# Layer 3 attention: scores of four images in 32-column matmuls, and a running sum carried by VectorE over alternately reversed token tiles

## Time and profile before

| what | value |
|---|---|
| time, median of 3 | 7589.85 us (7588.45 to 7601.01) |
| profiled execution | 7595.41 us, its span 7593.6 us |
| TensorE matmuls (PE), busy | 5500.5 us (72%) |
| VectorE (DVE), busy | 5163.7 us (68%) |
| GpSimd (POOL), busy | 3936.8 us (52%) |
| ScalarE (ACT), busy | 3675.9 us (48%) |
| mean granted TensorE clock | 0.836 |

### The profile page before, as it was taken

How to read it: one execution, slowest core, us unless ns; L and a number is a source line. 1 busy time by engine, 2 the same in 40 slices (tenths; PEclk the granted TensorE clock), 3 DMA queues, 4 the chain that set the end, 5 groups by cost and what they waited for, 6 DMA issues and landing times. The chain is left out here.

```text
span 7593.6 us, 69121 instructions
## 1 busy us (share of the span) xinstructions
PE 5500.5 (72%) x18310; PEld 2334.8 (31%) x18374; DVE 5163.7 (68%) x4617; ACT 3675.9 (48%) x6085; POOL 3936.8 (52%) x2088
## 2 busy tenths in 40 slices
PE   6566666666576566666666588778889998888789
PEld 2111122111121111121111144344443444343368
DVE  7999978999969999789999654555551114343311
ACT  5655655656556566565665444452115432222330
POOL 4988936988819889558998222003450003333200
PEclk8777878778787777788777788889999999999975
DMA  4777736777727777547777300000000000000014
GB/s 143 173 178 185 175 91 179 173 186 181 176 90 173 186 180 174 138 128 183 184 173 182 105 1 1 6 0 7 0 13 0 0 0 0 0 0 0 14 59 152
DMA packets 222518, 757.24 MB, mean 100 GB/s; under 512 B 32880, under 2 KB 33008, under 8 KB 219120
## 3 DMA queue, kind: packets, MB, share of 16 engines
q1 hardware_dynamic: 222192, 753.66, 39.1%
HBM read 634.00 MB, written 67.11 MB: 92 GB/s over the span
## 5 line engine op out<-in xcount | busy, mean ns | idle before, releaser
L853 POOL TENSOR_TENSOR l_R<-l_R 128x1024 f32<-128x1024 f32 x1024 | 2387.7, 2351 | 403.8 <-ACT l_AB L610 198.6
L966 DVE TENSOR_TENSOR_SCAN l_PS<-l_PS,l_HL,l_R 128x1024 f32<-128x1024 f32 x896 | 2107.8, 2352 | 226.2 <-ACT l_PS L676 104.1
L368 PE MATMUL l_PS<-l_S,l_SEL 96*128 96x512 bf16 x2048 | 793.8, 478 | 1416.2 <-ACT l_HL L689 1256.2
L676 ACT ACTIVATE l_PS<-l_PS,l_A 128x512 f32<-128x512 f32 x2048 | 1266.8, 657 | 892.5 <-PE l_PS L368 892.4
L972 DVE TENSOR_TENSOR l_R<-l_PS,l_R 128x1024 f32<-128x1024 f32 x896 | 1097.2, 1225 | 30.9
L368 PEld LDWEIGHTS l_PS<-l_S,l_SEL 96*128 96x128 bf16 x2048 | 139.8, 104 | 2222.6 <-ACT l_HL L689 1951.2
L1970 POOL TENSOR_TENSOR l3a_H<-l3a_SQ 128x512 f32<-128x512 f32 x128 | 175.6, 1372 | 1019.8 <-DVE l3a_SQ L2042 1019.8
L339 PE MATMUL l_PS<-l_R,l_W 128*128 128x512 f32 x1024 | 588.8, 705 | 49.9 <-ACT l_HI L660 48.3
L398 PE MATMUL l_PS<-l_R,l_W 128*32 128x512 f32 x4096 | 606.8, 719 | 20.0 <-DVE l_R L972 20.0
L1659 POOL TENSOR_TENSOR l2f_H<-l2f_PR 128x512 f32<-128x512 f32 x128 | 161.7, 1263 | 713.5 <-DVE l2f_PR L1742 707.8
L689 ACT COPY l_HL<-l_PS 128x1 f32<-128x1 f32 x896 | 144.2, 161 | 504.7 <-DVE l_R L972 503.8
(11 more groups left out here) (337 smaller groups left out, 9679.0 us busy)
## 6 DMA issues: line engine op xcount, KB each, us to landing
l_R<-l_du SPq DMA_DIRECT2D x1024, 512.0 KB, 6.3
l_du<-l_R SPq DMA_DIRECT2D x64, 512.0 KB, 2.8
l_R<-l_u SPq DMA_DIRECT2D x56, 512.0 KB, 9.8
l_R<-xT SPq DMA_DIRECT2D x8, 2048.0 KB, 8.4
l_S<-l_HI SPq DMA_DIRECT2D x256, 64.0 KB, 2.3
l_S<-l_MID SPq DMA_DIRECT2D x256, 64.0 KB, 5.4
l_S<-l_LO SPq DMA_DIRECT2D x256, 64.0 KB, 5.9
l_u<-l_R SPq DMA_DIRECT2D x32, 512.0 KB, 9.0
```

The lines of the kernel that those rows point to most:

```text
L368: nc.tensor.matmul(PS[:, 2 * (n % 2) + h, :], SEL[0:96, r * P:(r + 1) * P], S[:, k % 2, q, h * CH:(h + 1) * CH], start=True, stop=True).th ...
L676: ins = nc.scalar.activation(bank, bank, ACT.Exp, scale=A[:, k * NG + g:k * NG + g + 1])
L853: nc.gpsimd.tensor_tensor(DBU[n % BRING], DUB[n % DRING], BB[k % 2], ALU.mult).then_inc(dbu_up, 1)
L966: nc.vector.tensor_tensor_scan(to[:, ::turn], h[:, ::turn], DBU[n % BRING][:, ::turn], HL[:, k * NG + g:k * NG + g + 1], ALU.mult, ALU.add ...
```

```diff
-                for u in range(NU):
-                    b, h = divmod(u, HD)
-                    pe.wait_ge(k_up, j * NU + u + 1)
-                    nc.tensor.matmul(PS[:, u % 2, :], w("k", h * P, P), XN[:, bass.ds(b * TOK + j * CH, CH)],
-                                     start=True, stop=True).then_inc(k_mm, 1)
-                    if u >= 1:
-                        score(u - 1)
-                    if u == 16:
-                        turn(j)
-                score(NU - 1)
+                    for b in range(NB):
+                        ins = nc.tensor.matmul(PS[32 * b:32 * b + 32, S_BANK, :], q_col(h), ks(h, b), start=(h == 0),
+                                               stop=(h == HD - 1))
+                    ins.then_inc(s_mm, 1)
+
+                for h in range(HD):
+                    for b in range(NB):
+                        u = h * NB + b
+                        pe.wait_ge(k_up, j * NU + u + 1)
+                        nc.tensor.matmul(PS[:, K_BANKS[b], :], w("k", h * P, P), XN[:, bass.ds(b * TOK + j * CH, CH)],
+                                         start=True, stop=True).then_inc(k_mm, 1)
+                        if h and b == 1:
+                            score(h - 1)
+                    if h == 4:
+                        turn(j)
+                score(HD - 1)
...
                     def values(t):
                         if t % 4 == 0:
                             pe.wait_ge(xs_up, c0 + t // 4 + 1)
-                        pe.wait_ge(v_up, n0 + t + 1)
                         for half in range(2):
-                            ins = nc.tensor.matmul(PS[:, (t % 2) * 6 + half, :],
-                                                   XS[:, t // 4, (t % 4) * P:(t % 4 + 1) * P],
-                                                   w("v", half * CH, CH), start=True, stop=True)
-                        ins.then_inc(v_mm, 1)
+                            pe.wait_ge(v_up, (n0 + t) * 2 + half + 1)
+                            nc.tensor.matmul(PS[:, half, :], XS[:, t // 4, (t % 4) * P:(t % 4 + 1) * P],
+                                             w("v", half * CH, CH), start=True, stop=True).then_inc(v_mm, 1)
 
                     def running(t):
-
-                        pe.wait_ge(ve_up, n0 + t + 1 + 2)
-                        pe.wait_ge(w_up, n0 + t + 2)
+                        pe.wait_ge(carried, n0 + t + 1)
+                        pe.wait_ge(y_up, n0 + t + 1)
                         for half in range(2):
-                            nc.tensor.matmul(PS[:, 2 + half, :], w("upto"),
-                                             V[:, t % 2, 4 * half:4 * half + 4, :].rearrange("p h d -> p (h d)"),
-                                             start=True, stop=False)
-                            ins = nc.tensor.matmul(
-                                PS[:, 2 + half, :], w("last"),
-                                WP[:, (t + 1) % 2, 4 * half:4 * half + 4, :].rearrange("p h d -> p (h d)"),
-                                start=False, stop=True)
+                            ins = nc.tensor.matmul(PS[:, W_BANK[t % 2] + half, :], w("downto" if t % 2 else "upto"),
+                                                   V[:, t % 2, 4 * half:4 * half + 4, :].rearrange("p h d -> p (h d)"),
+                                                   start=True, stop=True)
                         ins.then_inc(w_mm, 1)
...
-                    def keep(t):
-                        act.wait_ge(w_mm, n0 + t + 1)
-                        act.wait_ge(y_up, n0 + t + 1)
-                        nc.scalar.copy(WP[:, t % 2, :, :].rearrange("p h d -> p (h d)"),
-                                       PS[:, 2:4, :].rearrange("p a n -> p (a n)")).then_inc(w_up, 1)
...
+                def expect(t):
+                    dve.wait_ge(v_up, (n0 + t) * 2 + 4)
+                    dve.wait_ge(w_mm, n0 + t + 1)
+                    nc.vector.tensor_tensor(V[:, t % 2, :, :], Vs[:, t % 2, :].rearrange("p (h d) -> p h d", h=HD),
+                                            by_head(ET, t), ALU.mult).then_inc(ve_up, 1)
+
+
+                def carry(t):
+                    s = slice(3 * P // 4, P) if t % 2 else slice(0, P // 4)
+                    dve.wait_ge(w_mm, n0 + t + 2)
+                    dve.wait_ge(ve_up, n0 + t + 3)
+                    v = V[s, t % 2, :, :].rearrange("p h d -> p (h d)")
+                    nc.vector.scalar_tensor_tensor(v, sums(t + 1)[s, :], w("carry")[s, bass.ds(jj * TB + t, 1)], v,
+                                                   ALU.mult, ALU.add).then_inc(carried, 1)
+
+                def weigh(t):
+                    dve.wait_ge(w_mm, n0 + t + 3)
+                    if t or not first:
+                        dve.wait_ge(h1_up, n0 + t)
+                    nc.vector.tensor_tensor(Y[:, :, :], sums(t).rearrange("p (h d) -> p h d", h=HD), by_head(RT, t),
+                                            ALU.mult).then_inc(y_up, 1)
+
+                expect(0)
+                for t in range(TB):
+                    carry(t)
+                    if t + 1 < TB:
+                        expect(t + 1)
+                    if t >= 1:
+                        weigh(t - 1)
+                    if t == 1 and not first:
+                        add(c0 - 1, 5)
+                    if t == 5:
+                        add(c0, 4)
+                weigh(TB - 1)
```

More of the change, by code:

```diff
@@ L55 @@
 PACK3 = [
-    ("ident", P), ("ones", P), ("center", P), ("eps", 1), ("upto", P), ("last", P),
-    ("k", HD * P), ("v", HD * P), ("q", HD * (2 * P - 1)),
+    ("ident", P), ("ones", P), ("center", P), ("eps", 1), ("upto", P), ("downto", P), ("turned", P),
+    ("carry", TOK // P), ("k", HD * P), ("v", HD * P), ("q", HD * 63),
 ]
@@ L1773, in layer3_attn @@
         RST = sb("RST", [P, 4, CH])
-        KS = SQ
-        SC = sb("SC", [P, 5, CH])
-        S, E, M, RU, U1 = (SC[:, n, :] for n in range(5))
+        SC = sb("SC", [P, 7, CH])
+        S, E, M, RU, U1, EV, RV = (SC[:, n, :] for n in range(7))
         ONE = sb("ONE", [P, CH])
@@ L1786, in layer3_attn @@
         V = SC[:, 0:4, :].rearrange("p (a c) n -> p a (c n)", a=2).rearrange("p a (h d) -> p a h d", h=HD)
-        WP = sb("WP", [P, 2, HD, P])
         Vs = RST[:, :, :].rearrange("p (a c) n -> p a (c n)", a=2)
@@ L1797, in layer3_attn, with sums @@
         tr_up, tr_out = sem("tr_up"), sem("tr_out")
-        xs_up, v_mm, v_up, ve_up, w_mm, w_up = (sem(n) for n in ("xs_up", "v_mm", "v_up", "ve_up", "w_mm", "w_up"))
-        y_up, h1_up, h2_up, y_mm, done, fresh = (sem(n) for n in ("y_up", "h1_up", "h2_up", "y_mm", "done", "fresh"))
+        xs_up, v_mm, v_up, ve_up, w_mm = (sem(n) for n in ("xs_up", "v_mm", "v_up", "ve_up", "w_mm"))
+        y_up, h1_up, h2_up, y_mm, done, carried = (
+            sem(n) for n in ("y_up", "h1_up", "h2_up", "y_mm", "done", "carried"))
         norm = Norm(nc, sem, PS, SQ, RST, w("center"), w("ones"), w("eps"))
         S_BANK, E_BANK, R_BANK = 2, 4, 5
+        K_BANKS, W_BANK = (0, 1, 6, 7), (2, 6)
+        def sums(t):
+            return PS[:, W_BANK[t % 2]:W_BANK[t % 2] + 2, :].rearrange("p a n -> p (a n)")
         NU = NB * HD
@@ L1804, in layer3_attn, with q_col, ks, forwards @@
         NT = TOK // P
-        def q_col(p, h):
-            return w("q", h * (2 * P - 1) + P - 1 - p, P)
+        def q_col(h):
+            return w("q", h * 63 + 31 - h, 32)
+        def ks(h, b):
+            return (SQ if h % 2 == 0 else RST)[:, b, :]
+        def forwards(ap):
+            return ap.rearrange("p (a two n) -> p two a n", two=2, n=P)[:, 0, :, :]
+        def backwards(ap):
+            return ap.rearrange("p (a two n) -> p two a n", two=2, n=P)[:, 1, :, :]
         block = ctx.enter_context(nc.Block())
@@ L1825, in turn @@
                 pe.wait_ge(r_up, j + 1)
-                pe.wait_ge(e_up, j + 1)
                 pe.wait_ge(tr_out, j * 2 + 1)
-                for src, bank in ((E, E_BANK), (RU, R_BANK)):
+                for src, bank in ((EV, E_BANK), (RV, R_BANK)):
                     for t in range(4):
@@ L1832, in turn, with score @@
                 ins.then_inc(tr_up, 1)
+            pe.sem_inc(s_mm, 2)
+            pe.sem_inc(w_mm, 2)
             with pe.Fori(0, NCH) as j:
-                def score(u):
-                    b, h = divmod(u, HD)
-                    if u == 0:
+                def score(h):
+                    if h == 0:
                         pe.wait_ge(s_out, j + 1)
-                    pe.wait_ge(k_up, j * NU + u + 1 + 2)
-                    nc.tensor.matmul(PS[:, S_BANK, :], q_col(32 * b + h, h), KS[:, u % 2, :], start=(u == 0),
-                                     stop=(u == NU - 1)).then_inc(s_mm, 1)
-                for u in range(NU):
-                    b, h = divmod(u, HD)
-                    pe.wait_ge(k_up, j * NU + u + 1)
-                    nc.tensor.matmul(PS[:, u % 2, :], w("k", h * P, P), XN[:, bass.ds(b * TOK + j * CH, CH)],
```

(92 more changed lines are left out.)

## The result

The changed kernel takes 7708.08 us (median of 4 runs, 7703.78 to 7717.25) against 7592.54 us (four runs of the kernel before): ratio 1.015, 95% interval 1.0138 to 1.0162. It is slower by 1.5%.

The account below looks back on a forecast made before the run. The prediction took TensorE to bound the score stage and a one-tile loop through the engines, with a lowered TensorE clock, the value stage: 7590 - 155 + 88 + 155 = 7678 us, given as 7680, range 7525 to 7810.

Parts of the forecast that it names:

- The score stage: Layer 3's attention scores: TensorE sets the pace, 192 fewer full-width scores take 165 us off, 10 us return; saving 155 us.
- The tail: Score stage, at each chunk's end: some 10 us of the 165 us saved were expected to come back.
- the price of a group of four: Score stage: four 32-column matmuls side by side should take about as long as one full-width matmul now, 0.86 us.
- The loop: Value stage: each tile closes a chain of 8.0 us through the engines; a block takes 61 instead of 55.6 us, +88 us.
- The clock: Value stage: TensorE idles 4 us per tile; if its clock's mean falls to about 0.65, 16 blocks lose 155 us.
- The strongest other way: Value stage: clock stays at 2.4 GHz despite gaps, only 88 us lost, kernel about 7525 us; faster was given 0.24.

## Why the prediction was right, and where its sizes were off

The forecast was slower, 7680 us with a range of 7525 to 7810; 7708 us was measured.

**Main cause.** The new value stage has the queues of two engines in an order that closes a loop for every tile: result(t-1) on TensorE, values(t+2) behind it, Silu, expect(t+2) (the product of the values with the exponentials) on VectorE, weigh(t) behind it, two sums on GpSimd, result(t). One exchange of two lines in VectorE's queue, with every instruction kept, took the kernel from 7708 to 7357 us; moving values ahead of result on TensorE instead took it to 7412 us. So the loss comes from the order, not from the work: the value stage went from 891 to 1146 us while TensorE's busy time in it fell from 777 to 739 us. Of these 254 us about 92 are the loop at full clock, and about 162 the lower clock that the gaps of the loop bring on TensorE. The score stage gave 144 us back, which leaves the kernel 1.5% slower.

**The score stage: right, 11 us too high.** The prediction took 165 us off for 192 scores fewer and gave 10 us back at chunk ends: 155 us. The stage fell from 472.5 to 328.1 us, 144 us, and with the score stage alone changed the kernel took 7446 us, 151 us less than before. The tail did not come: TensorE's waits for Silu at the scores are 8.8 us in the kernel before (first line) and 8.7 us in the changed one.

```profile
L1840 PE MATMUL l3a_PS<-l3a_SQ,l3a_W 128*128 128x512 f32 x512 | 262.7, 597 | 8.8 <-ACT l3a_SQ L1928 8.8
...
L1855 PE MATMUL l3a_PS<-l3a_RST,l3a_W 128*32 128x512 f32 x256 | 34.1, 605 | 8.7 <-ACT l3a_RST L1939 8.7
```

The other mis-sized term is the price of a group of four, taken as 0.86 us. In the changed kernel's timeline, four keys and one group:

```profile
5807.08 3.70 PE L1863 MATMUL l3a_PS<-l3a_XN,l3a_W 128*128 x8
5807.61 0.19 PEld L1863 LDWEIGHTS l3a_PS<-l3a_XN,l3a_W 128*128 128x128 f32 x1 [0.24 <-issue]
...
5810.71 1.06 PE L1855 MATMUL l3a_PS<-l3a_SQ,l3a_W 128*32 128x512 f32 x8
...
5811.70 0.30 PEld L1863 LDWEIGHTS l3a_PS<-l3a_XN,l3a_W 128*128 128x128 f32 x2 [0.84 <-ACT l3a_RST L1939]
5811.70 3.70 PE L1863 MATMUL l3a_PS<-l3a_XN,l3a_W 128*128 x8
```

From keys to keys it is 4.62 us; four keys at 0.86 are 3.43, so the group costs 1.19 us. 64 x 0.33 = 21 us, which is all that lies between 165 and 144; that the tail of 10 us did not come made half of this error good. Between keys a weight load runs while the pass before it is under way (5807.61); the next key's weights are loaded only as the group ends (5811.70). The Trainium skill says in "TensorEngine Tiling (Array Packing)", Key Properties, that changing the tiling mode drains TensorE; this trace agrees, with about 0.3 us for the way in and out; that draining is the whole of it is not shown.

**The loop: right in mechanism and size.** The prediction added 8.0 us per tile and 61 us per block at full clock, 978 us for the stage. In the changed kernel a tile at full clock takes 7.98 us. With TensorE's gaps filled by 14 unneeded matmuls of 128 columns per tile the clock was 0.99, a turn of the loop took 7.89 us on average, and the stage took 1029.7 us. About 47 of these are the filler's own, as it outlasts the gap at the end of each of the 16 blocks, so the loop alone makes some 983 us.

**The clock: the cost was right, the mean was not.** The prediction took a mean of 0.65, without a reason for this number, and 10 us more for the 18 us of TensorE work on a block's path: 155 us. The filled gaps brought the kernel from 7708 to 7591 us. They gave back 116 us of the stage as measured, about 162 us (10.1 per block) after the filler's own 47 us. The lengths of the matmuls bear this out without a subtraction: `values` and result, the two pieces of TensorE on the loop, took 369 and 118 us in the changed kernel (first two lines) and 246 and 88 us with the gaps filled, 153 us less.

```profile
L1884 PE MATMUL l3a_PS<-l3a_W,l3a_XS 128*128 128x512 f32 x512 | 369.4, 870 | 0.9 <-DVE l3a_RT L2007 0.9
L1902 PE MATMUL l3a_PS<-l3a_W,l3a_H 128*128 128x128 f32 x512 | 118.0, 368 | 380.7 <-POOL l3a_H L1978 380.7
...
L1884 PE MATMUL l3a_PS<-l3a_W,l3a_XS 128*128 128x512 f32 x512 | 246.2, 606 | 0.9 <-DVE l3a_RT L2010 0.9
L1905 PE MATMUL l3a_PS<-l3a_W,l3a_H 128*128 128x128 f32 x512 | 87.8, 294 | 59.8 <-POOL l3a_H L1981 59.8
```

The mean of the stage was 0.80. A mean over the stage also counts the gaps, where the clock costs nothing; what costs is the level at which the pieces on the chain run. In the changed kernel `values`, which follow the result right behind each gap, had a median pass of 1057 ns against 592 at full clock:

```profile
L1884 PE MATMUL l3a_PS<-l3a_W,l3a_XS x512: 590/1057/1217, 6081.7 to 7213.2; 128*128 128x512 f32 x171
```

18 us of work that take 10 us more run at a mean of 18/28 = 0.64. So 0.65 fits the path and not the stage, and as the prediction gave no reason for it, that the cost came out right is in part luck. The Trainium skill describes in "TensorE: Matmul & The Clock Gate", HAM oscillation, a loop whose wait for DMA in every turn puts TensorE back to the lower clock again and again. The trace agrees in part: here the wait is for GpSimd, and of the first five turns of each block, 80 in all, 14 took 8.1 us or less, as at full clock, and 66 took 8.5 to 10.3 us.

**The strongest other way** was the loop at full clock in spite of the gaps, 7525 us. The clock did fall. With the gaps filled, and the filler's 47 us taken off, the kernel would stand near 7544 us, so this alternative was well sized, and its condition did not hold.

**The sum.** 144 instead of 155 us saved, and 254 instead of 243 us lost: the two misses of 11 us point the same way and make 22 of the 30 us between 7678 and 7708. Of the other 8 us, 2.5 are the kernel before itself (7592.5 us, where the sum started from 7590). Some 6 are spread between runs: the two profiled executions, in which the stages were read, differ by 108 us and the medians by 115.5.

## What to carry to other kernels

Before costing a change to one engine's queue, follow the loop through all queues and count how many tiles it carries: with the product of the next tile ahead of the weighing of the last one a loop held one tile, and the stage took 1146 us; with the two exchanged it held two, and the stage took 791 us. Then look at the gap that such a loop leaves on TensorE, because the pieces right after the gap can run at the lower clock (here half of the `values` passes took 1.06 us or more, against 0.59 at full clock) and lie on the loop themselves. A part that saves work (here the 32-column scores, 151 us alone) is best timed without the part that reorders.

## What the runs showed of the hardware

- Extra work made the changed kernel faster: 1792 unneeded matmuls of 128 columns kept the granted clock of the stage at 0.99 instead of 0.80, and the kernel went from 7708 to 7591 us.
- In the kernel with weigh ahead of expect, GpSimd's sum of 128x256 took 0.72 us in 100 of 128 tiles, and 1.58 to 1.78 us in the 28 in which VectorE was multiplying two SBUF tensors (the values and the exponentials) beside it. The Trainium skill says in the "GPSIMD Engine Reference", Specifications, that the SBUF interfaces are shared with VectorE and contend with its instructions that have two SBUF inputs; the trace agrees. In the changed kernel whatever VectorE ran beside GpSimd's first sum had an input from PSUM, and the sum took 1.26 to 1.27 us in every tile; in the kernel before the same product of two SBUF tensors overlapped it in 48 of 128 tiles, up to 2.18 us, and the mean was 1.37 us.
- Four matmuls of 32 columns side by side cost 1.19 us between full-width ones, 0.33 more than one full-width matmul, not the same as one.
